# PNA, GCN, dilated quantile GNN and degree-normalised ring on 8 cores: padding, centring and rank products leave GpSimd, and the work is put in a new order

## The diff under test

- The memsets of `rowsel`, `emp`, `sgnT` and `table` on GpSimd go. The arrays come in whole from memory, with zeros in the rows that were padded (`pcol` 128 rows and not 64, `table` 128 rows and not 32), or are computed over 128 partitions; `rowgraph` is made by ScalarE from four constants (`rg`), `colsel` by memsets.
- The index of each partition comes from a second iota of GpSimd, no longer from the constants' transfer, and `place` is made in bf16 at once.
- The centring of the weights (`wc`) moves to VectorE (`ws`), its copies to ScalarE (`wx`); the identity is added with one matmul.
- The matrix with degrees is no longer made in `adjD`: `ds` multiplies the permutation by the adjacency and adds the permutation scaled by the degree (`PD`, from ScalarE's `pf`) with a second matmul for each graph.
- All nine rank products are VectorE's.
- The logarithm's table is loaded in the first step of ScalarE (`tb`), the square root's behind the one use of the logarithm (`lg`).
- SyncE reads the flag before it waits for the last store.
- The orders of all engines are new; TensorE's has no kw steps.

```diff
--- before.py
+++ after.py
@@ -57,7 +57,6 @@
-POOL_RANKS = (0, 4)
@@ -167,8 +165,8 @@
-DVE_RANKS = [r for r in sorted(range(RANKS), key=lambda r: LAST_STEP[r]) if r not in POOL_RANKS]
-LAST_RANK = DVE_RANKS[-1]
+RANK_ORDER = sorted(range(RANKS), key=lambda r: LAST_STEP[r])
+LAST_RANK = RANK_ORDER[-1]
@@ -185,34 +183,34 @@
 TENSOR_ORDER = """
-    wu:0@0 wu:1@0 wu:2@0 wu:3@0 wu:4@0 wu:5@0 wu:6@0 kc@0 rk@0 dg@0 dg@1 lv@0 qp@0 kc@1 rk@1 so1@0 nr@0 q1@0 qp@1 q2@0
-    lv@1 nr@1 ss@0 g0:0-0@0 g0:0-1@0 va@0 g0:1-0@0 wp@0 so1@1 g0:1-1@0 q1@1 rk2@0 g0:2-0@0 mt@0 g0:2-1@0 q2@1 so2@0
-    g0:3-0@0 g0:3-1@0 cr@0 yx@0 ym:1@0 wr:0@0 ptr@0 va@1 ss@1 wr:1@0 ymx:0@0 rk2@1 ym:0@0 g0:0-0@1 ymx:1@0 yb:0@0
-    so2@1 yb:1@0 g0:0-1@1 g0:1-0@1 yc:0@0 yc:1@0 cr@1 g0:1-1@1 g0:2-0@1 g0:2-1@1 ptr@1 b1@0 b2x@0 kw:1@0 b2@0 mt@1
-    g0:3-0@1 g0:3-1@1 ymx:0@1 g2:0@0 g2:1@0 yx@1 ymx:1@1 ym:0@1 yb:0@1 ym:1@1 yb:1@1 b3@0 yc:0@1 wr:2@0 yc:1@1 wr:0@1
-    ck@0 x2s@0 wr:1@1 kw:2@1 b1@1 b2x@1 kw:1@1 b2@1 wr:2@1 ds@0 ds@1 g2:0@1 g2:1@1 hx@0 hr:0@0 b3@1 kw:2@0 hr:4@0
-    hr:6@0 hr:8@0 hr:1@0 hr:5@0 hr:2@0 hr:3@0 hr:7@0 kw:5@0 c4@0 hx@1 kw:10@1 hr:0@1 x2s:0@1 kw:2@0 c6@0 hr:4@1 hr:6@1
-    hr:8@1 hr:1@1 hr:5@1 hr:2@1 hr:3@1 hr:7@1 x2s:1@1 c4:0@1 c4:1@1 kw:4@1 c6:0@1 kw:1@1 c6:1@1"""
+    wu:0@0 wu:1@0 wu:2@0 wu:3@0 wu:4@0 wu:5@0 wu:6@0 dg@0 kc@0 rk@0 lv@0 dg@1 kc@1 rk@1 qp@0 nr@0 lv@1 so1@0 q1@0
+    so1@1 q2@0 nr@1 qp@1 ss@0 g0:0-0@0 g0:0-1@0 va@0 g0:1-0@0 wp@0 q1@1 rk2@0 g0:1-1@0 g0:2-0@0 so2@0 g0:2-1@0 q2@1
+    mt@0 cr@0 g0:3-0@0 g0:3-1@0 yx@0 ptr@0 ss@1 ym:1@0 ymx:0@0 ym:0@0 wr:0@0 ymx:1@0 va@1 yb:0@0 yb:1@0 g0:0-0@1 rk2@1
+    yc:0@0 yc:1@0 g0:0-1@1 g0:1-0@1 mt@1 g0:1-1@1 so2@1 b1@0 g0:2-0@1 b2x@0 b2@0 g0:2-1@1 cr@1 g0:3-0@1 g0:3-1@1 yx@1
+    g2:0@0 ptr@1 g2:1@0 ymx:0@1 ym:0@1 ymx:1@1 yb:0@1 ym:1@1 yb:1@1 yc:0@1 wr:1@0 wr:2@0 yc:1@1 ck@0 b3@0 wr:0@1
+    wr:1@1 b1@1 b2x@1 b2@1 ds@0 wr:2@1 g2:0@1 g2:1@1 hx@0 hr:0@0 b3@1 ds@1 hr:4@0 hr:6@0 hr:8@0 hr:1@0 x2s@0 hr:5@0
+    hr:2@0 hr:3@0 x2s:0@1 hr:7@0 c4@0 hx@1 c6@0 hr:0@1 hr:4@1 hr:6@1 hr:8@1 hr:1@1 hr:5@1 hr:2@1 hr:3@1 hr:7@1 x2s:1@1
+    c4:0@1 c4:1@1 c6:0@1 c6:1@1"""
 SCALAR_ORDER = """
-    ld@0 rke@0 qo@0 k1@0 pm@0 rke@1 pl@0 ab@0 lg@0 ac@0 e0:0-0@0 asq@0 qo@1 e0:0-1@0 vt@0 rl@0 e0:1-0@0 k1@1 sd@0
-    rk2e@0 e0:1-1@0 pm@1 e0:2-0@0 mts@0 e0:2-1@0 k2@0 bx@0 ab@1 e0:3-0@0 sg@0 e0:3-1@0 pl@1 pte@0 wv:0@0 vt@1 ac@1
-    yme:0@0 wv:1@0 rk2e@1 asq@1 e0:0-0@1 yme:1@0 yse:0@0 yse:1@0 e0:0-1@1 k2@1 e0:1-0@1 n0q@0 e0:1-1@1 rt:0@0 sg@1
-    rl@1 e0:2-0@1 sd@1 b1e@0 e0:2-1@1 pte@1 n1q@0 rt:1@0 mts@1 e0:3-0@1 e0:3-1@1 e2:0@0 yme:0@1 e2:1@0 yme:1@1 yse:0@1
-    yse:1@1 wv:2@0 n0q@1 rt:0@1 wv:0@1 b3e@0 b1e@1 n1q@1 rt:1@1 wv:1@1 wv:2@1 dse@0 e2:0@1 e2:1@1 c2e:0@0 b3e@1
-    c2e:1@0 dse@1 n2q@0 rt:2@0 n3q@0 rt:3@0 c2e:0@1 c2e:1@1 tb@0 n2q:0@1 rt:2-0@1 n2q:1@1 rt:2-1@1 n3q:0@1 rt:3-0@1
-    n3q:1@1 rt:3-1@1"""
+    tb@0 ld@0 rg@0 rke@0 rke@1 qo@0 k1@0 pm@0 ab@0 pl@0 lg@0 ac@0 e0:0-0@0 asq@0 e0:0-1@0 vt@0 qo@1 e0:1-0@0 rl@0
+    rk2e@0 e0:1-1@0 sd@0 pm@1 k2@0 e0:2-0@0 e0:2-1@0 wx@0 mts@0 bx@0 sg@0 e0:3-0@0 pl@1 e0:3-1@0 pte@0 ab@1 ac@1
+    yme:0@0 k1@1 asq@1 wv:0@0 yme:1@0 rl@1 vt@1 yse:0@0 yse:1@0 sd@1 e0:0-0@1 n0q@0 e0:0-1@1 rt:0@0 rk2e@1 e0:1-0@1
+    e0:1-1@1 b1e@0 k2@1 mts@1 e0:2-0@1 n1q@0 e0:2-1@1 rt:1@0 e0:3-0@1 sg@1 e0:3-1@1 e2:0@0 pte@1 e2:1@0 yme:0@1 pf@0
+    yme:1@1 yse:0@1 yse:1@1 wv:1@0 n0q@1 rt:0@1 wv:2@0 wv:0@1 b3e@0 b1e@1 n1q@1 rt:1@1 wv:1@1 wv:2@1 dse@0 e2:0@1
+    e2:1@1 pf@1 dse@1 b3e@1 c2e:0@0 c2e:1@0 n2q@0 rt:2@0 n3q@0 rt:3@0 c2e:0@1 c2e:1@1 n2q:0@1 rt:2-0@1 n2q:1@1
+    rt:2-1@1 n3q:0@1 rt:3-0@1 n3q:1@1 rt:3-1@1"""
 SYNC_ORDER = "ld@0 st@0 st@1"
 VECTOR_ORDER = """
-    bz@0 ms@0 nb@0 gt@0 cd@0 ol@0 nb@1 dg@0 bi:0@0 la@0 dg@1 pl@0 P@0 fl@0 gt@1 ol@1 f1@0 cd@1 em@0 ws@0 h0:0-4@0 ng@0
-    h0:4-8@0 h0:8-13@0 dr@0 la@1 pl@1 fl@1 em@1 P@1 we@0 bi:1@0 h0:0-4@1 tr:0-0-4@0 tr:0-4-7@0 s2@0 h0:4-8@1
-    tr:0-7-10@0 dr@1 tr:1-0-4@0 tr:1-4-7@0 tr:1-7-10@0 ng@1 h2:0-3@0 we@1 h0:8-13@1 f2@0 h2:3-7@0 s2@1 nx:0@0
-    tr:0-0-4@1 h2:7-11@0 tr:0-4-7@1 tr:0-7-10@1 h2:0-3@1 nx:1@0 r1@0 r2@0 tr:1-0-4@1 h2:3-7@1 tr:1-4-7@1 tr:1-7-10@1
-    so:0-6@0 so:6-12@0 so:12-18@0 so:18-24@0 so:24-30@0 so:30-36@0 nx:0@1 ck@0 so:36-42@0 h2:7-11@1 so:42-48@0 wg:0@0
-    so:48-54@0 nx:1@1 r1@1 r2@1 so:54-60@0 so:60-66@0 wg:6@0 wg:8@0 wg:1@0 wg:5@0 wg:2@0 wg:3@0 wg:7@0 so:0-6@1 wg:4@0
-    so:6-12@1 so:12-18@1 so:18-24@1 so:24-30@1 so:30-36@1 so:36-42@1 so:42-48@1 wg:0@1 so:48-54@1 so:54-60@1 wg:4@1
-    nx:2@0 wg:6@1 so:60-66@1 wg:8@1 wg:1@1 wg:5@1 wg:2@1 wg:3@1 wg:7@1 nx:3@0 nx:2-0@1 nx:2-1@1 nx:3-0@1 nx:3-1@1"""
+    bz@0 ms@0 nb@0 gt@0 cd@0 ol@0 dg@0 nb@1 la@0 bi:0@0 pl@0 cd@1 fl@0 P@0 gt@1 em@0 ol@1 la@1 fl@1 dg@1 pl@1 P@1 f1@0
+    h0:0-4@0 h0:4-8@0 ng@0 h0:8-13@0 dr@0 ws@0 f2@0 we@0 bi:1@0 tr:0-0-4@0 s2@0 h2:0-3@0 tr:0-4-7@0 tr:0-7-10@0 em@1
+    ng@1 tr:1-0-4@0 tr:1-4-7@0 tr:1-7-10@0 dr@1 we@1 h0:0-4@1 h2:3-7@0 h2:7-11@0 h0:4-8@1 h0:8-13@1 nx:0@0 tr:0-0-4@1
+    tr:0-4-7@1 s2@1 tr:0-7-10@1 h2:0-3@1 nx:1@0 r1@0 r2@0 tr:1-0-4@1 tr:1-4-7@1 h2:3-7@1 h2:7-11@1 tr:1-7-10@1
+    so:0-6@0 so:6-12@0 so:12-18@0 so:18-24@0 so:24-30@0 so:30-36@0 nx:0@1 so:36-42@0 ck@0 so:42-48@0 wg:0@0 so:48-54@0
+    nx:1@1 r1@1 r2@1 so:54-60@0 so:60-66@0 wg:4@0 wg:6@0 wg:8@0 wg:1@0 wg:5@0 wg:2@0 wg:3@0 so:0-6@1 so:6-12@1
+    so:12-18@1 so:18-24@1 so:24-30@1 so:30-36@1 wg:7@0 so:36-42@1 so:42-48@1 so:48-54@1 wg:0@1 so:54-60@1 nx:2@0
+    wg:4@1 wg:6@1 so:60-66@1 wg:8@1 wg:1@1 wg:5@1 wg:2@1 wg:3@1 wg:7@1 nx:2-0@1 nx:2-1@1 nx:3@0 nx:3-0@1 nx:3-1@1"""
 GPSIMD_ORDER = """
-    cs@0 sk@0 ad@0 wc@0 pf@0 sk@1 odd@0 ad@1 pf@1 wgp:0@0 wgp:4@0 wgp:0@1 f3@0 wgp:4@1"""
+    cs@0 sk@0 odd@0 sk@1 f3@0"""
...
@@ -477,9 +477,9 @@
                 sp.dma_start(xT[1][:, :, :], x_t[:, PAIRS:2 * PAIRS, :]).then_inc(x_in[1], 16)
-                sp.dma_start(rowsel[0:SEL_ROWS, :], sel_rows).then_inc(rowsel_in, 16)
+                sp.dma_start(pcol[:, :], sel_rows).then_inc(rowsel_in, 16)
                 sp.dma_start(weights[:, :], w_rest).then_inc(w_rest_in, 16)
-                sp.dma_start(table[0:32, :, :, :].rearrange("p k a d -> p (k a d)"), tables).then_inc(table_in, 16)
+                sp.dma_start(table[:, :, :, :].rearrange("p k a d -> p (k a d)"), tables).then_inc(table_in, 16)
                 sp.dma_start(own_loop[:, :], adj_diag).then_inc(loops_in, 16)
...
@@ -581,7 +581,7 @@
                 for a in range(2):
-                    last = (add if a else new)(PA[t.b][0:32, 0:PAIRS * N], colsel[:, a, :], some2[t.b][:, a:G:2, :])
+                    last = (add if a else new)(PA[t.b][:, 0:PAIRS * N], colsel[:, a, :], some2[t.b][:, a:G:2, :])
                 last.then_inc(s["step_ps"], 1)
...
@@ -647,8 +647,7 @@
                     pe.wait_ge(s["emp"], given(t))
-                    pe.wait_ge(rowsel_in, 16)
-                    pe.wait_ge(made, 3)
+                    pe.wait_ge(graphs_ok, 1)
                 lo, hi, slots_in = ((0, SPLIT0, 4), (SPLIT0, W0, K0))[j]
...
@@ -813,10 +812,7 @@
 
-                if r in POOL_RANKS:
-                    pe.wait_ge(s["pool_weighed"], given(t, len(POOL_RANKS), POOL_RANKS.index(r) + 1))
-                else:
-                    pe.wait_ge(s["weighed"], given(t, len(DVE_RANKS), DVE_RANKS.index(r) + 1))
+                pe.wait_ge(s["weighed"], given(t, RANKS, RANK_ORDER.index(r) + 1))
                 for a in range(2):
...
@@ -827,12 +823,12 @@
                 pe.wait_ge(s["Pf"], given(t))
-                pe.wait_ge(s["adjD"], given(t))
                 pe.wait_ge(s["x1"], given(t))
...
                 for g in range(G):
-                    last = new(cols(PQ[t.b], g), Pf[t.b][:, g, :], adjD[t.b][:, g, :])
+                    last = (add if g else new)(cols(PQ[t.b], g), Pf[t.b][:, g, :], adjT[t.b][:, g, :])
+                    last = add(cols(PQ[t.b], g), PD[t.b][:, g, :], ident)
                 last.then_inc(s["adjDs_ps"], 1)
...
@@ -893,7 +889,8 @@
                 add(at, wat[0:64, :], flat(raw[0:64, 3:6, :]))
-                add(at[:, 0:D], ident, raw[:, 0, :]).then_inc(prod_ps, 1)
+                add(at[:, 0:D], ident, raw[:, 0, :])
+                add(at[:, 0:D], identb, unit[:, :]).then_inc(prod_ps, 1)
 
...
@@ -970,6 +967,15 @@
 
+            def pf(t):
+
+                act.wait_ge(s["P"], given(t))
+                act.wait_ge(rows_ok, 1)
+                A(Pf[t.b][:, :, :], Pb[t.b][:, :, :], ACT.Copy)
+                for g in range(G):
+                    last = A(PD[t.b][:, g, :], Pb[t.b][:, g, :], ACT.Copy, scale=factor(t, g, DEN1))
+                last.then_inc(s["Pf"], 1)
+
             def dse(t):
...
@@ -993,8 +999,8 @@
                 act.wait_ge(s["step_ps"], given(t))
-                act.wait_ge(made, 3)
-                A(flat(sgnT[t.b][0:32, :, :]), PA[t.b][0:32, 0:PAIRS * N], ACT.Sign, bias=step_at).then_inc(s["sgnT"], 1)
+                act.wait_ge(consts_in, 16)
```

(150 more changed lines are left out.)

## The program it belongs to

```python
x = _layernorm(x + pna(x, adj, W_pre, b_pre, W_post, b_post))     # mean, max, min, std of messages, times 1, log-degree scale and its inverse
x = _layernorm(x + adj @ (x @ weight) + bias)
# neighbours dilated (with over 10 of them, every skip-th is removed); weighted quantiles 0.25, 0.5, 0.75 over the rest
x = _layernorm(x + (relu((x + quantiles(x, dilated)) @ W1 + b1) @ W2 + b2) * mask)
x = _layernorm(x + ((adj + I) @ x) / (adj.sum(-1) + 1))
```

## Baseline

| what | before |
|---|---|
| time, median of 3 | 106.81 us (105.57 to 106.89) |
| profiled execution | 106.68 us, span of its slowest core 104.9 us |
| busy TensorE, VectorE, ScalarE, GpSimd | 81.6, 74.1, 58.4, 32.4 us |
| chain that ended last | VectorE 41%, TensorE 28%, ScalarE 17%, DMA 5%, issue 5% |
| drop, 8 comparisons of 128x128 bf16 | 4.6 us busy, mean 628 ns; two pieces of the chain, 1.74 and 2.76 us |
| sort on the chain | VectorE slot and hot of L1618, 8% and 8% |
| idle matmuls (ring from all_zero) | 35, 10.7 us busy |
| table loads of ScalarE | at 6.38, 21.52, 28.31, 93.80 and 95.72 us, 1.28 us each |

### Profiler output for the unedited kernel

The page is one execution under the profiler, slowest core; times in us unless marked ns, Lnnn a source line. Parts: engine busy times, 40 slices in busy tenths (PEclk is TensorE's granted clock), DMA queues, the critical chain, the costliest instruction groups (busy, mean ns, idle before and its releaser), DMA issues.

```text
span 104.9 us, 2082 instructions; the slowest of 8 cores (98.9 to 104.9 us)
## 1 busy us (share of the span) xinstructions
PE 81.6 (78%) x636; PEld 57.2 (55%) x636; DVE 74.1 (71%) x328; ACT 58.4 (56%) x195; POOL 32.4 (31%) x76
## 2 busy tenths in 40 slices
PE   5600599996959859989999998899999986993500
PEld 2100598743625548966764886584676535981400
DVE  1059737999947896714998798999999999600330
ACT  0040204899899849799966358384306401459730
POOL 5999660988867840000000000030200051000000
PEclk9999999999999999999999999999999999599855
DMA  0997000000000000000000000000000000010010
GB/s 16 192 278 185 17 0 0 3 6 0 3 0 3 0 0 0 6 0 0 0 0 3 6 0 0 0 0 6 0 3 0 3 0 6 0 50 0 0 49 20
DMA packets 1877, 2.25 MB, mean 21 GB/s; under 512 B 611, under 2 KB 1382, under 8 KB 1862
## 3 DMA queue, kind: packets, MB, share of 16 engines
q1 hardware_dynamic: 1424, 1.95, 7.2%
q10 hardware_dynamic: 438, 0.12, 0.6%
HBM read 1.80 MB, written 0.26 MB: 20 GB/s over the span
## 4 chain that ended last, share of the span: by engine, by line
DVE 41%; PE 28%; ACT 17%; DMA 5%; issue 5%; DVEq 0%; ACTq 0%
DVE slot L1618 8%; DVE hot L1618 8%; PE pna L499 6%; PE pna L496 6%; PE ring L496 5%; DMA consts_at<-consts_dram 5%; DVE drop L1474 4%; DVE hot L1486 3%; PE rest L496 3%; PE adj L499 2%; ACT sq L1088 2%; DVE ident L1367 2%; DVE ahead L1365 2%; PE adj L496 2%; PE ring L499 2%
## 5 line engine op out<-in xcount | busy, mean ns | idle before, releaser
L1273 POOL TENSOR_TENSOR slot<-slot,weigh 128x256 f32<-128x256 f32 x2 | 2.0, 989 | 37.9 <-DVEq L1625 37.9
L499 PE MATMUL ring<-all_zero 128*128 128x512 bf16 x35 | 10.7, 431 | 2.0 <-DVE all_zero L1438 1.3
L496 PE MATMUL ring<-hot,parts 128*128 128x512 bf16 (+1 forms) x48 | 11.1, 341 | 0.0
L1533 DVE TENSOR_TENSOR slot<-slot 128x32 f32<-128x32 f32 (+5 forms) x36 | 8.5, 287 | 1.8 <-ACT slot L1064 1.4
L1582 DVE RECIPROCAL st<-st 128x4 f32<-128x4 f32 (+1 forms) x10 | 1.7, 172 | 10.4 <-ACT st L1159 8.7
L1618 DVE TENSOR_TENSOR hot<-slot 128x32 f32<-128x32 f32 (+5 forms) x34 | 8.4, 282 | 0.8 <-ACT slot L1123 0.8
L1064 ACT ACTIVATE slot<-ring 128x512 f32<-128x512 f32 (+1 forms) x16 | 8.5, 536 | 0.2 <-PE ring L496 0.2
L1618 DVE TENSOR_TENSOR slot<-slot 128x32 f32<-128x32 f32 (+5 forms) x34 | 8.5, 276 | 0.0
L499 PEld LDWEIGHTS ring<-all_zero 128*128 128x128 bf16 x35 | 3.3, 109 | 5.7 <-issue 1.7
L1123 ACT ACTIVATE slot<-ring 128x384 f32<-128x384 f32 (+1 forms) x8 | 4.1, 507 | 4.0 <-PE ring L496 4.0
L496 PEld LDWEIGHTS ring<-hot,parts 128*128 128x128 bf16 x48 | 4.6, 98 | 2.9 <-DVE hot L1486 0.4
(11 more groups left out here) (263 smaller groups left out, 280.6 us busy)
## 6 DMA issues: line engine op xcount, KB each, us to landing
adjT<-adj_cols_dram SPq DMA_DIRECT2D x2, 256.0 KB, 6.3
weights<-w_rest_dram SPq DMA_DIRECT2D x1, 480.5 KB, 8.2
xT<-x_t_dram SPq DMA_DIRECT2D x2, 128.0 KB, 7.0
out_dram<-xo SPq DMA_DIRECT2D x2, 128.0 KB, 2.0
rowsel<-sel_rows_dram SPq DMA_DIRECT2D x1, 169.0 KB, 7.9
table<-tables_dram SPq DMA_DIRECT2D x1, 160.0 KB, 8.1
wpre<-w_pre_dram ACTq DMA_DIRECT2D x1, 64.0 KB, 6.8
wpre<-w_pre_dram SPq DMA_DIRECT2D x1, 64.0 KB, 7.4
```

The costliest lines, as they stand in the source:

```text
L496: return nc.tensor.matmul(*a, start=False, stop=True, skip_group_check=True, **k)
L499: return nc.tensor.matmul(*a, start=True, stop=True, skip_group_check=True, **k)
L1273: V.tensor_tensor(ranked(t, r), ranked(t, r), weights_of(t, r), ALU.mult).then_inc(s["pool_weighed"], 1)
L1533: mark((what, t.n, h), V.tensor_tensor(dst, dst, src, ALU.max))
```

## Forecast, written ahead of the run

The prediction took the start to be bound by VectorE slowed while GpSimd works, and ScalarE to limit the middle's gain. Its terms, -2.5 - 3 + 0.8 + 0.5 - 2.2 - 0.8 + 1, gave -6.2 us: 100.6 us, range 97.5 to 103.8.

## On the chip

Change in run time: -5.5%.

The changed kernel takes 100.64 us in the median of 4 runs (100.20 to 101.19), the kernel before 106.85 us (105.57 to 107.04): ratio 0.945, 95% interval 0.936 to 0.953. The profiled execution took 100.55 us; the span of its slowest core is 98.8 us, and those of the others lie within 2.1 us of it (before: 98.9 to 104.9 us). The ratios and intervals in this document compare executions of the faster state alone, so they are not quotients of the medians.

The account below looks back on a forecast made before the run.

Parts of the forecast that it names:

- the start: Up to the first comparisons: removing GpSimd's last padding memset and taking the index from GpSimd, not a transfer, gains 2.5 us.
- the middle: 20 to 38 us: drop comparisons shrink to about a third without GpSimd beside them; 3 us counted of VectorE's 4 to 5.
- The rival, new orders: Middle, from a follow-up's expectation: new orders, not quiet GpSimd, make the gain; that run then takes 100.5 to 102 us.
- The end: Between hidden layer and normalization: two table loads of 1.28 us go, a short wait for TensorE comes; gain 2.2 us.
- The clock: Last stage: without idle matmuls, more of it runs at granted clock 0.50, costing 1 us.
- The half clock from 66 us on: Without idle matmuls TensorE at half clock from 66 us costs some 6 us; with ScalarE's additions 109 us; slower chance 0.03.
- Sort and doubled products: Four rank products moved to VectorE cost 0.8 us; doubled degree-matrix products and their copies on TensorE and ScalarE cost 0.5 us.
- The flag: At the kernel's end: reading the flag while the last store is under way gains 0.8 us.

## Afterwards

### Why the prediction was right in sum and wrong in its steps

The forecast was 100.6 us, the measured time 100.64 us. That agreement is luck: on the slowest core the start came 3.3 us later than forecast and the middle gained 3.3 us more, and the smaller errors cancel too.

**The main cause.** The change gains mostly because GpSimd works much less beside VectorE, and VectorE's own instructions get shorter. From the first threshold comparison to the first turn's first norm the kernel before takes 36.8 us and the changed one 30.5 us (medians of eight cores); on core 0 GpSimd is busy 21.7 us of that stretch before and 8.7 us after, VectorE 27.2 us and 22.3 us. When GpSimd got about its old work back in the changed kernel, on a scratch array that nobody reads, the stretch took 34.6 us and the kernel 105.22 us, 0.996 of the kernel before (0.990 to 1.003). Eight one-hot comparisons rose from 1.45 to 3.75 us and seven folds from 1.52 to 4.03 us, beside GpSimd's instructions on 128x512 arrays. The scratch work isn't the old work instruction for instruction, so the 4.1 us of these 6.3 us is near, not exact.

The Trainium skill, SBUF — State Buffer, "Who interferes with whom", has VectorE and GpSimd share a pair of ports: between a tensor_scalar in a two-port mode and any GpSimd instruction, the one that is issued first holds the pair for its whole length and the other waits, and a tensor_tensor with two SBUF inputs conflicts with a GpSimd instruction that reads SBUF, but not with one that only writes. The traces agree on both: in the kernel before, masks that waited in a memset's time ended at 9.2 and 11.5 us on the slowest core, half-way through and at the end of two equal memsets (6.93 to 11.45 us), while on core 0 a link comparison of two inputs ran in 0.68 us at 7.84 us, inside the memset; in the kernel with scratch work the folds slowed down beside GpSimd's operations on two arrays.

**The rival, new orders.** The kernel before with the new orders of TensorE, VectorE and ScalarE and all of GpSimd's work took 0.984 of its time (0.969 to 0.999), and the middle stretch 35.7 us and not 36.8 us. The orders count for about 1 us there; they don't make the result. With the 4.1 us from above, about 1 us of the 6.3 us is left, and no run isolated it.

**The step on the start failed.** It had the padding's end and an index of GpSimd's own give 2.5 us, and it read the 2.15 us of the first link comparison, against 0.68 us later, as that comparison slowed by GpSimd's memset. These lines of the kernel before, of its slowest core and then of core 0, show otherwise:

```profile
9.20 2.33 DVE L1367 TENSOR_SCALAR ident<-place,consts_at 128x128 f32<-128x128 bf16 x1
9.38 2.15 DVE L1349 TENSOR_TENSOR linkT<-adjT,diag_low 128x512 bf16<-128x512 f32 x1
```

```profile
6.94 4.51 POOL L1221 MEMSET table<- 32x2560 bf16 x2
7.84 0.68 DVE L1349 TENSOR_TENSOR linkT<-adjT,diag_low 128x512 bf16<-128x512 f32 x1
```

The memset held the masks; the link comparison ended together with the mask `ident` in front of it, at 11.53 us, and on core 0 it took 0.68 us inside the memset. The size of the padding was about right for a core that met it: with the last two memsets alone gone from the kernel before, a core whose masks began at 6.4 us either way compared at 9.01 us and not at 11.99 us. The medians were 103.46 and 106.74 us, but the executions of the two kernels overlap (102.73 to 104.42 and 103.37 to 109.05 us). What cancelled this gain is that the change also lets ScalarE use the logarithm once before it issues its transfers. That use waits for a memset of GpSimd, so the constants are issued at 3.08 us and not at 0.72 us, and land at 10.67 us; TensorE's first products multiply by a column of them. The threshold comparison came at 12.79 us and not at 11.98 us on the slowest core, and on the five cores that had it at 6.8 to 7.5 us before it came 3.4 to 5.4 us later. With these two steps exchanged, the transfers issued ahead of the logarithm, the changed kernel took 96.77 us against 100.64 us: this one place costs 3.9 us (the ratios to the kernel before are 0.906 and 0.945). The prediction followed the index and overlooked the other reader of the constants, the degree products, and the wait in front of the issue.

**The middle was mis-sized.** Its mechanism held: the eight drop comparisons (they mark the neighbours to leave out) went from 4.6 to 1.5 us on the slowest core, a third, as forecast. But the middle was put at 3 us, of 4 to 5 us that VectorE would win, on the ground that ScalarE limits it (16.18 us busy of the 18 us from 20 to 38 us). It was 6.3 us: ScalarE is busy 16.89 us of 18 in the changed kernel (48 instructions and not 41), and TensorE went from 14.07 to 17.64 us. A busy share of 90% on ScalarE was no bound on how much earlier its work could come.

**The end was right.** Two table loads of 1.28 us stood between the hidden layer and the last norms; forecast 2.2 us, measured 2.3 us (8.1 to 5.8 us). Taken out of the kernel before alone, they gave the same 2.3 us in that stretch. The Trainium skill, ScalarE: Activation LUTs, "What ACT_TABLE_LOAD costs", has about 1283 ns for the load, and the trace agrees (1.28 us). Its further 1380 ns of drain for each switch would make, as an estimate, 5.3 us of two; here the measurement decides, as the stretch shortened by 2.3 us and ScalarE's lines of the kernel before leave no room for a drain around a load:

```profile
95.10 0.20 ACT L1165 ACTIVATE unused<-gt 128x1 f32<-128x1 bf16 x1
...
95.50 0.20 ACT L1088 ACTIVATION_READ_ACCUMULATOR sq<-adj 128x1 f32 x1
95.72 1.28 ACT L1159 ACT_TABLE_LOAD   x1
97.02 0.30 ACT L1159 ACTIVATE st<-st,consts_at 128x2 f32<-128x2 f32 x1
```

**The clock was right in kind, and its size depends on what it is held against.** Forecast 1 us, measured 1.3 us on the slowest core, for the stretch of the last rank products (6.1 to 7.4 us). The granted clock was 0.59 in it, mostly 0.50, TensorE's lower level of 1.2 GHz. Before it fell TensorE was busy 2.17 us of 3, and 1.74 us of 3 while it fell (same core, 76 to 79 us and 79 to 82 us):

```profile
76.00:79.00 3.00, 2.17 (x29) 1.57 (x24) 3.00 (x20) 0.74 (x2) 0.00 (x0) 1.00 0.00 0
79.00:82.00 3.00, 1.74 (x12) 1.27 (x12) 2.97 (x17) 1.32 (x10) 0.00 (x0) 0.82 0.00 0
```

The half clock from 66 us on, which the forecast named as the strongest way to a slower kernel, did not come: it was still 1.00 from 76 to 79 us. With ten idle matmuls back in the changed kernel it stayed at 1.00 and the stretch took 4.9 us, the kernel 97.72 us. So the change leaves 2.9 us there, part of which the kernel before lost as well: its stretch took 4.6 us on three cores and 5.9 to 6.1 us on the other five.

**Sort and doubled products**: forecast +1.3 us together, measured +0.3 us in the stretch that holds them. The sign is wrong once the orders are set apart: with the new orders and the old work the stretch took 39.3 us (median of the cores), where the kernel before takes 38.2 us and the changed one 38.4 us. So the orders cost about 1.1 us there and the moved work gained about 0.9 us; which part of it did is open.

**The flag gave nothing.** Forecast 0.8 us; from the end of the last norm to the end of the span it took 3.84 us before and 3.96 us after. SyncE's wait for the last store fell from 1.8 to 1.1 us, but its wait for TensorE's sequencer at the end rose from 0.6 to 1.3 us, so that both sums are 2.4 us. The step took the flag's read for the only thing behind the store; what else holds the end is open, as no run isolated it.

### What to carry to other kernels

Count a helper engine's work as a possible cost of the engine beside it, even when nobody waits for the helper: take the slowest copies of one instruction shape beside the fastest, and look at what GpSimd ran at that moment. When a transfer is moved or its issuer gets a step in front of it, list every reader of what it brings, not only the one the change takes away. When a prediction sums gains of several places, measure each stretch afterwards: a sum can be right with half of its terms wrong.

### What was not expected of the hardware

The same program ran in two ways on the cores of one execution. In the kernel before five cores compared at 6.8 to 7.5 us and three at 10.3 to 12.0 us, and the last of them set the time. On core 0 the constants let the masks begin at 4.74 us, and each took 0.25 to 0.53 us; on core 3 they began at 5.87 us and on core 6 at 6.34 us, and those that met GpSimd's memsets of 6.93 to 11.45 us took 1.7 to 2.3 us each. The comparison with the thresholds came at 7.48, 10.33 and 11.98 us: 1.6 us at a landing became 4.5 us.

Ten idle matmuls of about 0.25 us each, in gaps of TensorE near the end, gave back 2.9 us of 100.64 us, where 1.3 to 2 us had been expected. The same lower clock cost nothing that shows near the start of the changed kernel: from 12 to 20 us it was 0.50 on cores 0, 1, 3 and 5 and 1.00 on cores 2, 4 and 6, and from the threshold comparison to the first norm the first took 30.2 to 30.9 us and the others 30.4 to 31.1 us.
